# An audio tower's layer in three stages instead of two: a batch's softmax attention two periods behind its first half

**Profiler page.** The page is one execution under the profiler, slowest core; times in us unless marked ns, Lnnn a source line. Parts: engine busy times, 40 slices in busy tenths (PEclk is TensorE's granted clock), DMA queues, the critical chain, the costliest instruction groups (busy, mean ns, idle before and its releaser), DMA issues.

```text
span 1838.0 us, 26059 instructions
## 1 busy us (share of the span) xinstructions
PE 1360.4 (74%) x9552; PEld 938.0 (51%) x9552; DVE 968.1 (53%) x3125; ACT 604.1 (33%) x1513; POOL 404.7 (22%) x282
## 2 busy tenths in 40 slices
PE   0514147987698887986698876987698886987797
PEld 0413136555575565545574565545565565555545
DVE  3534652757166552767166552766166652756371
ACT  0202022352315521352315531352315531452253
POOL 4627331401213110411213110411212120410100
PEclk9755567698858986699858986698859886698789
DMA  5532136001620135001620135001620135000400
GB/s 128 137 83 62 51 75 143 12 11 46 146 46 2 47 71 120 12 18 39 150 42 2 47 71 119 12 20 37 150 42 2 47 74 116 12 19 29 93 2 19
DMA packets 52967, 108.25 MB, mean 59 GB/s; under 512 B 13435, under 2 KB 37481, under 8 KB 52002
## 3 DMA queue, kind: packets, MB, share of 16 engines
q1 hardware_dynamic: 47974, 101.83, 24.1%
q0 software_dynamic: 4608, 4.66, 0.9%
q10 hardware_dynamic: 260, 0.10, 0.1%
HBM read 73.43 MB, written 32.16 MB: 57 GB/s over the span
## 4 chain that ended last, share of the span: by engine, by line
PE 45%; DVE 21%; DMA 18%; issue 5%; ACT 5%; SPq 3%; POOL 3%; DVEq 0%; ACTq 0%; POOLq 0%
PE ps L537 8%; PE ps L369 8%; PE ps L557 7%; PE ps L395 6%; PE ps L573 6%; DVE unread L1309 6%; DVE mxh L1365 5%; DMA part_d<-work 4%; DMA pq<-part_d 3%; DMA part_d<-pT 3%; DMA fk_nd<-prob_row 3%; PE ps L379 2%; SPq L739 2%; ACT pT L955 1%; PE ps L359 1%
## 5 line engine op out<-in xcount | busy, mean ns | idle before, releaser
L1365 DVE TENSOR_REDUCE mxh<-ps 105x1 f32<-105x263 f32 x960 | 357.1, 424 | 209.5 <-PE ps L537 202.1
L955 ACT ACTIVATE pT<-ps 105x263 f32<-105x263 f32 x960 | 306.0, 397 | 217.4 <-PE ps L557 214.2
L537 PE MATMUL ps<-sk,sa_w 112*105 112x263 bf16 x960 | 290.6, 385 | 30.4 <-DVE mxh L1365 17.9
L557 PE MATMUL ps<-sa_w,sk 115*105 115x263 bf16 x960 | 220.4, 305 | 13.8 <-ACT pT L955 6.8
L369 PE MATMUL ps<-yT_nd,w_s 96*128 96x263 f32 (+3 forms) x640 | 212.1, 499 | 12.1 <-ACT yT_nd L923 8.5
L537 PEld LDWEIGHTS ps<-sk,sa_w 112*105 112x105 bf16 x960 | 134.4, 156 | 164.3 <-DVE mxh L1365 130.8
L1216 DVE TENSOR_REDUCE top<-ps 105x12 f32<-105x768 f32 x80 | 76.4, 957 | 256.6 <-PE ps L395 253.1
L369 PEld LDWEIGHTS ps<-yT_nd,w_s 96*128 96x128 f32 (+3 forms) x640 | 146.1, 235 | 61.3 <-issue 13.2
L557 PEld LDWEIGHTS ps<-sa_w,sk 115*105 115x105 bf16 x960 | 116.5, 131 | 93.6 <-ACT pT L955 84.1
L982 POOL TENSOR_TENSOR rstd<-var_e,neg_half 105x5 f32<-105x5 f32 x24 | 29.9, 1244 | 557.3 <-DVE var_e L1178 556.5
L573 PE MATMUL ps<-pT,va_w 105*32 105x263 f32 x1920 | 135.9, 401 | 5.1 <-ACT pT L955 5.1
(11 more groups left out here) (163 smaller groups left out, 1702.5 us busy)
## 6 DMA issues: line engine op xcount, KB each, us to landing
part_d<-work SPq DMA_DIRECT2D x48, 197.2 KB, 9.1
fk_nd<-prob_row SPq DMA_DIRECT2D x8, 861.3 KB, 5.9
pq<-part_d SPq DMA_DIRECT2D x16, 394.5 KB, 8.6
pk<-part_d SPq DMA_DIRECT2D x16, 394.5 KB, 8.8
sa_w<-part_d SPq DMA_DIRECT2D x16, 394.5 KB, 8.6
part_d<-pT SPq DMA_DIRECT2D x32, 197.2 KB, 9.9
sk<-part_d SPq DMA_DIRECT2D x16, 394.5 KB, 8.4
pq<-part_d SPq DMA_DIRECT2D x8, 591.8 KB, 6.1
```

The lines of the kernel that those rows point to most:

```text
L537: pe.matmul(ps[0:TP, k, 0:n], sa[0:SK, h, cols(t)], sk[0:SK, h, W2C * half:W2C * half + n], start=True, stop=True).then_inc(q["s1_ready"], 1)
L557: pe.matmul(ps[0:TP, k, 0:W2C], sk[:, h, cols(t)], sa[:, h, W2C * half:W2C * (half + 1)], start=True, stop=True).then_inc(q["s2_ready"], 1)
L955: act.activation(pT[:, n % 2, i % GH, W2C * half:W2C * (half + 1)], ps[0:TP, a_bank["s2", item], 0:W2C], ACT.Exp, scale=DH ** -0.5).then_i ...
L1365: dve.tensor_reduce(mxh[:, h, t, half:half + 1], ps[0:TP, a_bank["s1", item], 0:W2C - half], AX.X, ALU.max).then_inc(q["s1_free"], 1)
```

**Old kernel.**

| | before |
|---|---|
| time, median of 3 (lowest to highest) | 1839.43 us (1836.84 to 1842.25) |
| the profiled execution's own time | 1839.85 us |
| its span | 1838.0 us |
| PE, matmuls busy | 1360.4 us (74%) |
| PE weight loads busy | 938.0 us (51%) |
| VectorE busy | 968.1 us (53%) |
| ScalarE busy | 604.1 us (33%) |
| GpSimd busy | 404.7 us (22%) |
| chain that ended last, by engine | PE 45%, VectorE 21%, DMA 18%, issue 5%, ScalarE 5% |
| granted TensorE clock, mean | 0.782 |
| the transfer `part_d<-work` on the chain, starts, in successive batches | 899.26, 1106.35, 1310.51 us |
| 480 to 710 us, PE busy | 181.60 us of 230.00 |
| 1170 to 1400 us, PE busy | 191.20 us of 230.00 |

**Computes.**

```python
h = tok(x)                                   # top_k of 750 tokens, the rows in sorted order
h = h + attn(layernorm(h))                   # exp features of q and k, ctx = kp^T v, out @ Wo
u = layernorm(h)
probs = softmax(u @ w_router.T)              # 4 experts, each takes the top 262 tokens
y = layernorm(u) * gamma1 + beta1            # masked by expert: 24, 48, 96 or 192 channels
f = dispatch(y) @ w1.T + b1                  # 768 hidden, and q, k, v of 192 each
a = softmax(q @ k.T / 4) @ v                 # 12 heads, 525 x 525
o = dispatch(concat(gelu(f_hidden), a)) @ w2.T + b2
out = h + u + combine(o)
```

**Patch.** The slots change: the router, the ranks and the work before them move later within the period, Q, K and V from slots 129 to 140 to slots 239 to 251, the hidden layer from 154 to 258 and the scores from 170 to 288, with 0.92 slots per step where it was 0.8. Buffers are given out anew: the parts of Q and K and their remainders lie in `pT`, the attention's output and the result in `xn` and `xT` where they had been in `sa_w`, and what is loaded of w2 lies beside `pk`. Waits are added and dropped to suit, and the one-input additions on GpSimd get a second operation, a product with 1.0. The slots of the selection stay.

```diff
@@ -50,38 +50,33 @@
 PERIOD = 140
 SELECT, SELECT_EACH = -45, 18
 AT = {"xn_load": -16, "ln1": -12, "xn": -9, "xT": 0, "xT4": 0.8, "q0": 1.6, "q1": 3.4, "k0": 5.2, "k1": 7, "v": 8.8,
-      "v4": 10.8, "ssT": 11.6, "ss": 13, "top": 30, "shift": 35, "ctx": 57, "ctxT": 59.5, "nd0": 62, "nd1": 64.5,
-      "nd2": 67, "aT": 74.5, "aT4": 75.5, "load": 40, "wo": 77, "wo4": 79.5, "ln2": 80.5, "u": 84.5, "ln3": 88,
-      "router": 91.5, "prob": 101, "y": 101.1, "exps": 103.5, "ranks": 110, "yT": 129, "yT4": 130, "Q0": 131,
-      "Q1": 132.8, "K0": 134.6, "K1": 136.4, "V": 138.4, "V4": 140.4}
-AT.update({f"mq{t}": 18 + 1.1 * t for t in range(TT)})
-AT.update({f"mk{t}": 24.5 + 1.1 * t for t in range(TT)})
-AT.update({f"fk{t}": 43 + 1.1 * t for t in range(TT)})
-AT.update({f"fq{p}": 48.5 + 0.8 * p for p in range(H // 2)})
-AT.update({f"ndT{t}": 69.5 + 0.8 * t for t in range(TT)})
+      "v4": 10.8, "ssT": 11.6, "ss": 13, "top": 37, "shift": 41, "ctx": 67, "ctxT": 69.5, "nd0": 71.5, "nd1": 73.9,
+      "nd2": 76.3, "aT": 87, "aT4": 88, "load": 60, "wo": 89.5, "wo4": 92, "ln2": 93, "u": 97, "ln3": 100.5,
+      "router": 104, "prob": 113.5, "y": 113.6, "exps": 116, "ranks": 124, "yT": 239.5, "yT4": 240.3, "Q0": 241.5,
+      "Q1": 243.3, "K0": 245.1, "K1": 247, "V": 249, "V4": 251}
+AT.update({f"mq{t}": 20 + 1.2 * t for t in range(TT)})
+AT.update({f"mk{t}": 27 + 2 * t for t in range(TT)})
+AT.update({f"fk{t}": 48 + 1.9 * t for t in range(TT)})
+AT.update({f"fq{p}": 57.5 + 1.3 * p for p in range(H // 2)})
+AT.update({f"ndT{t}": 78.5 + 1.6 * t for t in range(TT)})
 HIDDEN = [f"g{f}" for f in range(HID // 128)]
-AT.update({name: 154 + 2 * f for f, name in enumerate(HIDDEN)})
+AT.update({name: 258 + 2.2 * f for f, name in enumerate(HIDDEN)})
 LEFT = 1.7
-NORM, ROUTER, RANKS = 0.5, 1.8, 3.0
-
-SCORES, STEP = PERIOD + 30, 0.8
+NORM, ROUTER, RANKS = 0.5, 1.8, 4.0
+
+SCORES, STEP = 288, 0.92
 NS = 20 * NG
 OFF = 29
 PV_LAG = 3
 ROWS_AT = (22, 46, 63)
 TAIL = SCORES + STEP * (NS + OFF + PV_LAG + 1) + 1
 AT.update({f"NdT{t}": TAIL + 0.9 * t for t in range(TT)})
-AT.update({"AT": TAIL + 6, "AT4": TAIL + 7})
-AT.update({f"z{t}": TAIL + 8.5 + 2.7 * t for t in range(TT)})
-END = TAIL + 24
-
-
-PAIRS = {name: (2, 3) if slot < SCORES - PERIOD + 24 else (3,) for name, slot in AT.items() if slot < 100}
-PAIRS.update({name: (0, 1, 2, 3) for name in ("xT", "xT4", "q0", "q1", "k0", "k1", "v", "v4", "yT", "yT4", "Q0", "Q1",
-                                              "K0", "K1", "V", "V4")})
-PAIRS.update({name: (2, 3) for name in HIDDEN})
-PAIRS.update({f"{name}": (0, 1, 2) for name in [f"NdT{t}" for t in range(TT)] + ["AT", "AT4"]
-              + [f"z{t}" for t in range(TT)]})
+AT.update({"AT": TAIL + 8, "AT4": TAIL + 9})
+AT.update({f"z{t}": TAIL + 11 + 2.6 * t for t in range(TT)})
+END = TAIL + 25
+
+
+PAIRS = {name: (2, 3) if slot < 36 else (3,) if slot < 95 else (0, 1, 2, 3) for name, slot in AT.items()}
 PV_PAIR = 2
 
...
-        pk = sb("pk", [SK + NPART, H, KP], BF16)
+        pk_w = sb("pk_w", [128, H // 2 * KP])
+        pk = pk_w[0:SK + NPART, :].bitcast(BF16).rearrange("p (h c) -> p h c", c=KP)
+        w2h_in = pk_w[:, 0:HID // 128 * 2 * C].rearrange("p (k n) -> p k n", n=2 * C)
+        w2a_in = pk_w[0:CH, HID * 3:HID * 3 + 4 * C].rearrange("p (k n) -> p k n", n=2 * C)
...
-        left_b = gT_w[0:CH, 0:2 * KP].rearrange("p (g c) -> p g c", g=2)
         sa_w = sb("sa_w", [128, H // 2 * KP])
         sa = sa_w[0:SK + NPART, :].bitcast(BF16).rearrange("p (h c) -> p h c", c=KP)
         sk = sb("sk", [SK + NPART, H, KP], BF16)
         va_w = sb("va_w", [128, TT * H * 2 * DH])
         va = va_w[0:TP, :].rearrange("p (t h d) -> p t h d", t=TT, h=H)
         pT = sb("pT", [TP, 2, GH, KP])
-        sq = pT[0:CH, 0, :, :].rearrange("p (i g) c -> p i g c", g=2)
-        ssT = pT[0:64, 1, 3, :]
-        part_b = [w.bitcast(BF16).rearrange("p (k g c) -> p k g c", k=NPART, g=2) for w in (
-            gT_w[0:CH, 2 * KP:5 * KP], pT[0:CH, 1, 0:3, :].rearrange("p a c -> p (a c)"))]
+        pT_w = pT[0:CH, :, :, :].rearrange("p a j c -> p (a j c)")
+        part_b = [pT_w[:, 3 * KP * i:3 * KP * (i + 1)].bitcast(BF16).rearrange("p (k g c) -> p k g c", k=NPART, g=2)
+                  for i in range(2)]
+        left_b = pT_w[:, 6 * KP:8 * KP].rearrange("p (g c) -> p g c", g=2)
+        sq = pT_w[:, 0:4 * KP].rearrange("p (i g c) -> p i g c", i=2, g=2)
+        ssT = pT_w[0:64, 4 * KP:5 * KP]
         mxh = sb("mxh", [TP, H, TT, 2])
         neg = sb("neg", [TP, 2, TT, GH])
         neg_p = sb("neg_p", [TP, NG, TT, NPART, GH], BF16)
         rows = sb("rows", [NPART * GH, NG, KP], BF16)
 
-        late = sa_w[0:TP, :]
-        atb = late[:, 0:TT * C].rearrange("p (t c) -> p t c", t=TT)
-        aTb = late[0:CH, TT * C:TT * C + 2 * KP].rearrange("p (g c) -> p g c", g=2)
+        atb, aTb = xn, xT
         base_b = sb("base_b", [TP, TT, C])
+        b2_in = base_b[:, 0:2, :].rearrange("p t c -> p (t c)")
         z = atb
...
-                    yield SELECT + 12
+                    yield SELECT + 13
...
                     scattered(sp, b)
                     if b:
                         filled(sp, b - 1, "aT4")
+                    if b >= 3:
+                        sp.wait_ge(q["stored"], 16 * (b - 2))
                     sp.dma_start(xn[:, :, :], kept_tokens(b)).then_inc(q["xn_in"], 16)
...
                             sp.wait_ge(q["s2_ready"], SECOND * b)
-                            sp.wait_ge(q["stored"], 16 * b)
...
                         if b and name == "xT":
                             filled(act, b - 1, "wo4")
+                            if b >= 3:
+                                filled(act, b - 3, f"z{TT - 1}")
                         turned(b, name, xT)
...
                                 if b >= 2:
-                                    act.wait_ge(q["p_used"], TT * NG * (b - 1))
+                                    for j in (2, 3):
+                                        act.wait_ge(away_sem[j], 16 * len(part_rows[j]) * (b - 1))
...
 
                                 if b:
-                                    filled(act, b - 1, f"z{TT - 1}")
                                     act.wait_ge(q["p_used"], TT * NG * b)
-                                else:
-                                    act.wait_ge(q["rank"], SP_T * B)
...
                     for name in ("AT", "AT4"):
                         yield on(b, name)
+                        if name == "AT":
+
+                            filled(act, min(b + 2, B - 1), "wo4")
+                            if b:
+                                filled(act, b - 1, f"z{TT - 1}")
                         turned(b, name, aTb)
 
                 def hidden(b):
                     for f, name in enumerate(HIDDEN):
                         yield on(b, name)
                         if f == 0:
-                            act.wait_ge(away_sem[2], 16 * len(part_rows[2]) * (b + 1))
-                            act.wait_ge(q["lo_b"], 4 * (b + 1))
+                            if b:
+                                filled(act, b - 1, f"z{TT - 1}")
+                            else:
+                                act.wait_ge(q["rank"], SP_T * B)
                         out_of(b, name, split2(gT[:, f, :]), halves(b, name, 128), ACT.Gelu)
...
-                        pool.tensor_scalar(fk[:, t, :], fk[:, t, :], 1e-4, None, ALU.add).then_inc(q["eps_k"], 1)
+                        pool.tensor_scalar(fk[:, t, :], fk[:, t, :], 1e-4, 1.0, ALU.add, ALU.mult).then_inc(q["eps_k"], 1)
...
                     dve.tensor_copy(ym[:, :, C:], chosen[:, 0, :].unsqueeze(2)).then_inc(q["ym"], 1)
+                    yield on(b, AT["yT"] - 1)
                     if b:
                         filled(dve, b - 1, f"NdT{TT - 1}")
                     dve.memset(yT[:, :, K:], 0.0).then_inc(q["chosen"], 1)
...
                         yield on(b, AT[f"NdT{t}"] + 0.5)
+                        if t == 0:
+
+                            filled(dve, min(b + 2, B - 1), "aT4")
+                            if b:
+                                dve.wait_ge(q["stored"], 16 * b)
                         divided(b, f"NdT{t}", 1, t, atb)
```

More of the change, by code:

```diff
@@ L193, in tower @@
         nd = fk_nd[:, 0:NG * KP].rearrange("p (g c) -> p g c", g=NG)
-        w2h_in = fk_nd[:, 0:HID // 128 * 2 * C].rearrange("p (k n) -> p k n", n=2 * C)
-        w2a_in = fk_nd[0:CH, HID * 3:HID * 3 + 4 * C].rearrange("p (k n) -> p k n", n=2 * C)
-        b2_in = fk_nd[0:TP, HID * 3 + 4 * C:HID * 3 + 6 * C]
         cT = sb("cT", [128, NG, 2 * M])
@@ L264, in tower @@
                  "s1_free s2_ready s2_free p_used pv_free res stored xn_in "
-                 "ident tie tie_s setup summed permuted tok_w_in w_early w1_late w2_late w_rest pj_out "
+                 "ident tb_in tie tie_s setup summed permuted tok_w_in w_early w1_late w2_late w_rest pj_out "
```

(31 more changed lines are left out.)

**After the run.** The edit saved 2.4% of the run time.

The changed kernel took 1791.6 us (median of 4 runs, 1788.17 to 1805.57) against 1838.13 us of the kernel before on the same chip: 0.976 of its time, 95% interval 0.9727 to 0.9793. It is 47 us faster, and 122 us slower than the 1670 us forecast.

What follows compares the result with a forecast made beforehand. TensorE was taken to set the pace, about 80% busy in a 206 us period. Seven such periods become six of 170 us plus lone stages of 150 and 118 us: 1685 us, less some 15 for overlap, 1670 us, range 1600 to 1750.

Steps and rivals of the forecast that it cites:

- the period of 170 us: Shared period, one batch's first half beside another's attention: smaller waits and a faster clock cut about 36 us from 206 us.
- the wait for q's parts: At the seam, TensorE's 12.5 us wait for q's DRAM round trip shrinks to some 5 us, features filling in.
- The clock's 15 us a period: After the seam's first gap, TensorE's clock stays up over most of 58 us granted 0.50, giving back some 15 us.
- The ranks off the path: At the seam, ranks made a period ahead of their use take TensorE's 8.4 us wait for masked tokens off the path.
- The sum: Whole kernel: 1839 - 7 x 206 + 6 x 170 + 150 + 118 = 1685 us, less some 15 us for overlap.
- The price of the extra stage: Fill and drain: a first half alone at 150 us, an attention alone at about 118 us; the extra stage costs 62 us.
- The rival: At q's round trip TensorE's queue still stops, attention steps wait, period stays 206 us: about 1900 us; slower given 0.07.

Runs made afterwards that it cites:

- run 14: Not a run label: in "then run 14 us" the verb says that the ranks take 14 us on VectorE.

**Why the prediction was wrong.**

The direction was right, the size was not: 168 us were forecast and 47 measured.

**What made it faster.** The main cause is the shared period, in which one batch's first half runs beside another's attention: it fell from 206.3 to 189.6 us, and over five of them that is 83.6 us. Of these, 62.7 us are matmuls that took less time for the same work (TensorE busy 841.7 us before, 779.0 us after, at a mean granted clock of 0.80 and 0.83), and 20.9 us are less idle time. The largest single piece is the hidden layer: its matmuls had stood in a stretch granted 0.50 and stand in one granted 1.00 now, and went from 526 and 502 to 384 ns, 46 us over all eight batches. This is read from the two traces; no run moved the hidden layer alone. A lead-in (the time up to batch 1's q store) shorter by 20.7 us is the second gain; it was not forecast, and its parts were not taken apart. GpSimd's quicker additions are not the cause of the whole: put alone into the kernel before, they gave 0.9992 of its time, with a lead-in 4.8 us shorter.

**The step that failed: the period of 170 us.** It was to lose 36 us: 15 us from the clock, and about 21 us of waits, namely the wait for q's parts cut from 12.5 to 5 us, the wait of 8.4 us for the ranked tokens taken off the path, and smaller ones. It lost 16.7 us: TensorE's busy time fell by 12.5 us a period, and its idle time by 4.2 us. So what failed is the waits.

- *The clock's 15 us a period.* Nearly right in size, as far as the 12.5 us of busy time show it. The reason given was right in part only. The hidden layer left the slow stretch; but the features behind the seam (the place where one batch's first half ends and the next one's begins) still run at the 1.2 GHz level (0.50 from 1013 to 1043 us), and they do so even where the wait at the seam is gone (0.52 over 45 us, behind 14 us at 1.00).
- *The wait for q's parts.* Better than forecast: in a shared period none is left for q's parts, and 1.5 us for k's.
- *The ranks off the path.* This is the miss. Their result is used a period later, as the prediction said, but the ranks themselves stayed in VectorE's queue between one batch and the next. They wait 11 to 13 us for the probabilities to go out to DRAM and come back, then run 14 us, and what the next batch's q and k need stands behind them. A second chain from the same probabilities runs through the issue queue: their landing, the output store, and the token load into the buffer that the output had been given. TensorE waits 17.3 us a period there for the next batch's tokens, where it had waited 19.7 us for the other two things: the gap at the seam was not removed but given another end.
- *That this is the cause was shown by taking both chains away.* With the result in its own buffer and the token load and layer norm early, the kernel took 0.9626 of the time before, and a wait of 17.0 us a period stayed, now for the remainders of q (what is left of q after its first bf16 part), which stood behind the ranks. With the ranks alone moved behind those remainders it took 1.002, and the wait for the tokens was 15.1 us. With both it took 0.9324, against 0.976 for the change as it is, and no such wait was left. This is about two thirds of the way to the forecast, which was 0.909 of the time before.
- *The rest.* The sum took no account of VectorE. Scores set beside the features put their maxima beside the features' maxima: VectorE is busy 26.6 of 30 us there, and in the kernel without the seam's wait, where most of the ranks stand there too, 42.2 of 45 us. TensorE waits 14.2 us a period for maxima of the scores in that kernel, 3.8 in the change. So of the 17 us of wait taken from the seam some 10 came back, and its period is 181 us, not 170. This is also why moving the ranks alone made the kernel slower than the change. That VectorE holds TensorE there is read from the waits; no run made its work shorter.

**The price of the extra stage** was put too low. It was forecast as 62 us less some 15, and comes to about 70 us. The first half that now runs alone took 167 us, not 150, and its interval became only 33.9 us shorter; TensorE waits 28.5 us at its seam too, and with both chains gone it took 145 us. The last interval became 86.7 us longer although its first part is a shared period too; if that one fell by 16.7 us like the other five, the second attention alone cost some 103 us (an estimate), which is about the 118 less 15 that were put down.

**The rival** (the queue stops for q's parts, the period stays at 206 us, 1900 us in all) did not come about: the wait for q's parts vanished from the shared periods.

**What to carry to other kernels.**

Work whose result is not needed for a long time is still on the path while it stands, waiting, ahead of urgent work in the same engine's queue; moving the consumer is not enough, the producer and its wait must move behind what the next batch needs first. Before an overlap is priced, list for every stretch all engines that the added work uses: attention steps set beside features were priced for TensorE alone, and TensorE then waited there for VectorE. And where two chains from one event end at the same place, taking away one of them can show little of what they cost: here the one gained 1.4%, the other lost 2.7% because its work came to stand in a worse place, and only both together gained 4.5%.

**What the runs showed of the hardware.**

GpSimd adds a constant to 768 elements on each of 105 partitions in 2147 ns when it has that operation alone, and in 866 ns when a product with 1.0 follows in the same instruction; for 526 elements on each of 128 it is 1567 and 662 ns. In the kernel before with nothing else changed the form with the product takes 862 and 636 ns. The store of the probabilities landed in 2.3 us at the seam of the kernel before and in 7.3 us at the new one, where the parts of Q and K of another batch go out and come back at the same time (125 GB/s from 955 to 980 us).
